# Attention masks as multiplications on DVE instead of matmuls on TensorE

### Which function is being tuned?

```python
def sdpa(q, k, v, mask):
    scores = jnp.einsum('bhqd,bhkd->bhqk', q, k) / np.sqrt(HD).astype(np.float32)
    scores = jnp.where(mask, scores, jnp.float32(-1e+30))
    probs = jax.nn.softmax(scores, axis=-1)
    return jnp.einsum('bhqk,bhkd->bhqd', probs, v)
...
causal = i[:, None] >= i[None, :]
...
diff = i[:, None] - i[None, :]
mask = (diff >= 0) & (diff < WIN)
...
x = x + global_latent_attn(rmsnorm(x, norm1_w), g_wq, g_kv_down, g_k_up, g_v_up, g_wo)
x = x + local_gqa_attn(rmsnorm(x, norm2_w), l_wq, l_wk, l_wv, l_wo)
```

### What was edited?

The mask matmuls go. The exponentials are taken of the unmasked scores, and DVE multiplies those of a masked unit by a tile of 0 and 1, in place, once ScalarE has written them. The products with the values wait for these multiplications where the unit is masked, and stand one unit later in TensorE's stream; the copies, sums, transposes and divisions behind them move by one unit too, and the last but one division of the second attention goes behind the loop.

```diff
-    put("negcausal", np.where(i[:, None] <= i[None, :], 0.0, NEG))
-    put("negband", np.where((i[None, :] - i[:, None] >= 0) & (i[None, :] - i[:, None] < WIN), 0.0, NEG))
+    put("causal", i[:, None] <= i[None, :])
+    put("band", (i[None, :] - i[:, None] >= 0) & (i[None, :] - i[:, None] < WIN))
...
 ScalarE
                         for q in range(T - 1):
-                            if i == ENDS[q] + 2:
+                            if i == ENDS[q] + 3:
                                 oparts_copy(q, P, ENDS[q])
...
-                        if b and g == 1:
+                        if b and g == 2:
                             oparts_copy(b - 1, LOCAL[b - 1][1], len(GLOBAL_UNITS) + 4 * b - 1)
...
 DVE
+                def mask(i, use, name, at, nq):
+
+                    v.wait_ge(evac.sem, evac.at(s, use + 1))
+                    p = probs[:, i % (3 * KVH), 0:J * nq].rearrange("p (j n) -> p j n", j=J)
+                    masked.inc(nc.vector.tensor_tensor(p, p, const(name)[:, at:at + nq].unsqueeze(1).to_broadcast([P, J, nq]), ALU.mult))
...
-                    for i in range(G):
+                    for i, (qt, g, kt) in enumerate(GLOBAL_UNITS):
+                        if kt == qt:
+                            mask(i, 12 + i, "causal", 0, P)
                         if i == 1:
                             gate_weights()
...
-                            if i == ENDS[q] + 4:
+                            if i == ENDS[q] + 5:
                                 divide(q, P)
-                            if i == ENDS[q] + 7:
+                            if i == ENDS[q] + 8:
                                 oT_copy(q * P, P)
...
                     for i, (b, g) in enumerate(LOCAL_UNITS):
-                        if b and g == 3:
-                            divide(b - 1, LOCAL[b - 1][1])
-                        if b >= 2 and g == 1:
+                        q0, nq, k0 = LOCAL[b]
+                        mask(i, 12 + G + 12 + i, "band", q0 - k0, nq)
+                        if b >= 2 and g == 0:
+                            divide(b - 2, LOCAL[b - 2][1])
+                        if b >= 2 and g == 2:
                             oT_copy(*LOCAL[b - 2][0:2])
                         if i in COMBINE_L:
                             combine()
...
                     while yused.n < 24:
                         combine()
+                    divide(len(LOCAL) - 2, LOCAL[-2][1])
                     oT_copy(*LOCAL[-2][0:2])
...
 TensorE
-                    if mask:
-                        m, at = mask
-                        for d in range(2):
-                            nc.tensor.matmul(dst[d], ident16[:, :], masks16[:, m, at:at + nq].unsqueeze(1).to_broadcast([P, J, nq]),
-                                             start=True, stop=False)
...
-                        if g == 0 and i:
-                            values_g(i - KVH)
+                        if g == 1 and i > 1:
+                            values_g(i - KVH - 1)
...
-                            if i == ENDS[q] + 3:
+                            if i == ENDS[q] + 4:
                                 if q == 0:
                                     pe.wait_ge(cwT_sb.sem, cwT_sb.at(s, 1))
                                 sum_parts(q, P)
-                            if i == ENDS[q] + 6:
+                            if i == ENDS[q] + 7:
                                 turn_out(q, q * P, P)
-                            if i == ENDS[q] + 9:
+                            if i == ENDS[q] + 10:
                                 project_out(q, wo_g, q + 1)
...
-                        if g == 0 and b:
+                        if g == 1 and b:
                             values_l(b - 1)
-                        if b and g == 2:
+                        if b and g == 3:
                             sum_parts(b - 1, LOCAL[b - 1][1])
-                        if b >= 2 and g == 0:
+                        if b >= 2 and g == 1:
                             turn_out(b - 2, *LOCAL[b - 2][0:2])
```

More of the change, by code:

```diff
@@ L34 @@
 BIG = 1.0e30
-NEG = -30000.0
 LIFT = 7.0
@@ L58 @@
                ("cos_l", T * HD), ("sin_l", T * HD // 2), ("nsin_l", T * HD // 2),
-               ("negcausal", P), ("negband", P), ("cos1", LEN), ("sin1", LEN), ("iota", E), ("base", E), ("tok", T), ("len", T), ("half", T), ("dump", SLOTS // P * 2),
+               ("causal", P), ("band", P), ("cos1", LEN), ("sin1", LEN), ("iota", E), ("base", E), ("tok", T), ("len", T), ("half", T), ("dump", SLOTS // P * 2),
                ("sum_parts", KVH * VD)]:
@@ L122 @@
 COMBINE_L = [6 + 2 * k for k in range(3 * T - EARLY)]
-LN_STEPS, VEC_STEPS, L_STEPS, SETUP_A, SETUP_B = 14, 90, 57, 11, 22
+LN_STEPS, VEC_STEPS, L_STEPS, SETUP_A, SETUP_B = 14, 90, 57, 9, 20
 def program(nc, a, out, seqs=SEQS, dbg=None):
@@ L150, in program @@
         ident16 = sb("ident16", [P, P], F16)
-        masks16 = sb("masks16", [P, 2, P], F16)
         lift = sb("lift", [P, 1])
@@ L333, in program @@
         values = Signal("values", 2)
+        masked = Signal("masked", T * KVH + len(LOCAL_UNITS))
         filled = Signal("filled", RING_USES)
@@ L656, in _ @@
             setup(nc.vector.tensor_copy(ident16[:, :], ident))
-            setup(nc.vector.tensor_copy(masks16[:, 0, :], const("negcausal")))
-            setup(nc.vector.tensor_copy(masks16[:, 1, :], const("negband")))
             setup(nc.vector.memset(lift[:, :], LIFT))
@@ L1189, in keep_warm, with scores, values_products @@
                     for _ in range(n):
-                        nc.tensor.matmul(b[:, :], ident16[:, :], masks16[:, 0, :].unsqueeze(1).to_broadcast([P, J, P]), start=True, stop=True)
-                def scores(g0, k_off, q0, nq, mask):
+                        nc.tensor.matmul(b[:, :], ident16[:, :], ident16[:, :].unsqueeze(1).to_broadcast([P, J, P]), start=True, stop=True)
+                def scores(g0, k_off, q0, nq):
                     use = filled.n
                     pe.wait_ge(evac.sem, evac.at(s, use + 2 - R))
-                    dst = [ring_at(use + d)[:, 0:J * nq] for d in range(2)]
-                    if mask:
-                        m, at = mask
-                        for d in range(2):
-                            nc.tensor.matmul(dst[d], ident16[:, :], masks16[:, m, at:at + nq].unsqueeze(1).to_broadcast([P, J, nq]),
-                                             start=True, stop=False)
                     for d in range(2):
                         rows = slice(32 * (g0 + d), 32 * (g0 + d) + 32)
[L1204 to L1209, removed]
+                        filled.inc(nc.tensor.matmul(ring_at(use + d)[:, 0:J * nq], QKT[rows, J, k_off:k_off + P], QKT[rows, 0:J, q0:q0 + nq],
+                                                    start=True, stop=True))
+                def values_products(first_slot, nq, vblk, blk, first, last):
                     for g in range(KVH):
@@ L1309, in scores_g @@
                         qt, g, kt = U[i]
-                        scores(g, kt * P, qt * P, P, (0, 0) if kt == qt else None)
+                        scores(g, kt * P, qt * P, P)
                     def values_g(i):
@@ L1315, in values_g @@
                             pe.wait_ge(oparts_sb.sem, oparts_sb.at(s, qt))
-                        values_products(i, 12 + i + KVH - 1, i % (3 * KVH), P, kt, qt, kt == 0, kt == qt)
+                        if kt == qt:
+                            pe.wait_ge(masked.sem, masked.at(s, KVH * (qt + 1)))
+                        else:
+                            pe.wait_ge(evac.sem, evac.at(s, 12 + i + KVH))
+                        values_products(i % (3 * KVH), P, kt, qt, kt == 0, kt == qt)
                     scores_g(0)
@@ L1366, in scores_l @@
                         q0, nq, k0 = LOCAL[b]
-                        scores(g, k0, q0, nq, (1, q0 - k0))
+                        scores(g, k0, q0, nq)
                     def values_l(b):
                         pe.wait_ge(oparts_sb.sem, oparts_sb.at(s, T + b))
-                        values_products(len(GLOBAL_UNITS) + KVH * b, 12 + len(GLOBAL_UNITS) + 12 + KVH * b + KVH - 1, KVH * b % (3 * KVH),
-                                        LOCAL[b][1], b, b, True, True)
+                        pe.wait_ge(masked.sem, masked.at(s, KVH * (T + b + 1)))
+                        values_products(KVH * b % (3 * KVH), LOCAL[b][1], b, b, True, True)
                     scores_l(0)
```

### Where does the old version spend its time?

The page is one execution under the profiler, slowest core; times in us unless marked ns, Lnnn a source line. Parts: engine busy times, 40 slices in busy tenths (PEclk is TensorE's granted clock), DMA queues, the critical chain, the costliest instruction groups (busy, mean ns, idle before and its releaser), DMA issues.

```text
span 2628.0 us, 45633 instructions
## 1 busy us (share of the span) xinstructions
PE 2250.6 (86%) x14822; PEld 1392.9 (53%) x14822; DVE 1187.3 (45%) x4584; ACT 1352.9 (51%) x2313; POOL 255.8 (10%) x262
## 2 busy tenths in 40 slices
PE   3899888888898989889898889989899898989954
PEld 1455555546455555655555464555645555564533
DVE  4334534635454463535446354453634346353542
ACT  2656554554655555465555546555464645546500
POOL 0000010101001010100101010010101001010035
PEclk9999999999999999999999999998999989899977
DMA  6000000000000000000000000000000000000002
GB/s 168 1 5 5 2 14 1 10 5 10 5 1 14 1 10 5 10 5 1 14 1 10 5 10 5 1 14 1 10 5 2 14 1 10 5 10 5 1 16 29
DMA packets 52758, 29.25 MB, mean 11 GB/s; under 512 B 16729, under 2 KB 49378, under 8 KB 52450
## 3 DMA queue, kind: packets, MB, share of 16 engines
q1 hardware_dynamic: 45538, 23.38, 3.2%
q0 software_dynamic: 6912, 2.18, 0.7%
HBM read 16.04 MB, written 10.63 MB: 10 GB/s over the span
## 4 chain that ended last, share of the span: by engine, by line
PE 60%; issue 18%; DVE 13%; ACT 4%; POOL 2%; DMA 1%; SPq 1%; POOLq 0%; DVEq 0%; ACTq 0%
PE bank L1176 16%; PE bank L1153 10%; PE bank L1211 6%; PE bank L1220 4%; PE bank L1204 4%; PE bank L1200 4%; PE bank L1190 3%; PE bank L1260 2%; PE bank L1298 2%; PE bank L1235 1%; ACT QKT L560 1%; PE bank L1120 1%; PE bank L1228 1%; PE bank L1289 1%; DMA out_dram<-hidT,add_at 1%
## 5 line engine op out<-in xcount | busy, mean ns | idle before, releaser
L1176 PE MATMUL bank<-w,hidT 128*128 128x128 f32 x4608 | 661.2, 284 | 36.1 <-DVE acc L859 33.3
L1176 PEld LDWEIGHTS bank<-w,hidT 128*128 128x128 f32 x4608 | 572.3, 192 | 179.2 <-issue 90.3
L568 ACT ACTIVATE probs<-bank,lift 128x512 f32<-128x512 f32 (+2 forms) x1024 | 582.6, 636 | 156.1 <-PE bank L1204 145.4
L550 ACT ACTIVATE hidT<-bank,b 128x512 f32<-128x512 f32 x576 | 369.9, 697 | 254.1 <-PE bank L1153 253.5
L859 DVE SCALAR_TENSOR_TENSOR acc<-bank,cw,acc 128x128 f32<-128x128 f32 x512 | 173.0, 348 | 525.5 <-PE bank L1176 352.6
L479 POOL TENSOR_TENSOR small<-small,consts 128x4 f32<-128x4 f32 x66 | 67.1, 1017 | 2085.4 <-DVE small L728 992.0
L1211 PE MATMUL bank<-probs,V 128*32 128x512 f32 (+2 forms) x2048 | 245.5, 551 | 0.0
L574 ACT ACTIVATE oparts<-bank 128x384 f32<-128x384 f32 (+2 forms) x160 | 82.0, 512 | 298.0 <-PE bank L1211 298.0
L1153 PE MATMUL bank<-xnT_hi,w_hi 128*128 128x512 f16 x576 | 235.1, 408 | 0.2
L1153 PE MATMUL bank<-xnT_hi,w_lo 128*128 128x512 f16 x576 | 233.3, 405 | 0.0
L1153 PE MATMUL bank<-xnT_lo,w_hi 128*128 128x512 f16 x576 | 231.1, 401 | 0.0
(11 more groups left out here) (199 smaller groups left out, 2654.6 us busy)
## 6 DMA issues: line engine op xcount, KB each, us to landing
x<-x_dram SPq DMA_DIRECT2D x17, 256.0 KB, 3.1
xn_d<-xn SPq DMA_DIRECT2D x16, 256.0 KB, 2.3
out_dram<-out_sb SPq DMA_DIRECT2D x16, 256.0 KB, 2.4
hidT<-in_L_ffn_w_dram SPq DMA_DIRECT2D x1, 2048.0 KB
slot_d<-entry,slot POOLq DMA_INDIRECT x128, 2.2
w_a<-in_L_ffn_W_dram SPq DMA_DIRECT2D x1, 1024.0 KB, 9.8
w_b<-in_L_ffn_V_dram SPq DMA_DIRECT2D x1, 1024.0 KB, 9.0
out_dram<-zero_rows_dram SPq DMA_DIRECT2D x1, 1024.0 KB, 10.8
```

Source lines behind the costliest of these rows:

```text
L550: evac.inc(nc.scalar.activation(hidT[:, k % 3, c, :], ring_at(evac.n)[:, :], ACT.Gelu, bias=b1[:, e, c:c + 1], scale=1.0 / W1_SCALE))
L568: evac.inc(nc.scalar.activation(probs[:, i % (3 * KVH), 0:n], b[:, 0:n], ACT.Exp, bias=lift[:, 0:1], scale=ATT_SCALE))
L1176: ins = nc.tensor.matmul(y, hidT[:, n % 3, c, t * P:(t + 1) * P], w2[:, e, c, :], start=(c == 0), stop=(c == HC - 1 and e != E))
```

### How fast was the old version?

| what | us |
|---|---|
| time, median of 3 runs | 2606.4 |
| the profiled execution's own time | 2629.81 |
| its span in the trace | 2628.0 |
| TensorE busy, matmuls | 2250.6 (86%) |
| ScalarE busy | 1352.9 (51%) |
| DVE busy | 1187.3 (45%) |
| mask matmuls, 640 of them, busy | 172.6 |
| one sequence's first attention, 674 to 712 us: TensorE, DVE, ScalarE busy | 36.12, 8.18, 26.18 of 38.00 |
| its second attention, 735 to 767 us: TensorE, DVE, ScalarE busy | 30.32, 9.07, 16.66 of 32.00 |

### What was predicted before the run?

TensorE was taken to set the pace in both attention stages. Removing mask matmuls saves 109 us over 16 sequences, delays give back 43, a net of 66 us: 2540 us, range 2490 to 2590.

### Faster or slower?

Slower: a run takes 1.3% more time than it did.

The changed kernel takes 2644.23 us (median of 4 runs, 2629.84 to 2652.02) against 2604.45 us before (median of 4): a ratio of 1.0133, 95% interval 1.0068 to 1.0198. On a second chip the ratio was 1.0095 (1.0051 to 1.0138). The change makes the kernel slower by about one per cent. Since the kernel before varies by itself, on two further chips from 2601 us at a granted clock of 0.962 to 2659 at 0.929, every ratio here is to the kernel before on the same chip, without executions more than 1.5% above the fastest of their kernel. The profiled executions happen to have the same span, 2628.0 us, so the two traces show what was exchanged for what, not the size of the loss.

The account below looks back on a forecast made before the run.

Parts of the forecast that it names:

- 2.7 back for waits on DVE: Both attention stages: late expert weights 0.9 us, stage ends about 1.0, held combines perhaps 0.8; 43 us in all.
- the pairs that were not counted: First attention's first two mask pairs, where ScalarE's exponentials set the start; in the second, eleven of twelve pairs' worth counted.
- The price of the masks on TensorE: Mask matmuls removed: 6 x 0.53 = 3.2 us in the first attention, 11 x 0.33 = 3.6 us in the second.
- a delay at the stage's end: Ends of both attention stages: a mask and a late division join the chain, about 1.0 us a sequence.
- The weights that come later: Start of the first attention: expert weights stand behind two masks, so the matmul waiting for them comes about 0.9 us later.
- Combines held on DVE: Attention stages: combines held behind masks on DVE stall TensorE for perhaps 0.8 us a sequence.
- The way to the other side that the prediction named: Some 16 second products per sequence each wait a 0.55 us mask: 141 us back, about 2668 us; slower by over 1%: 0.08.
- The masks on DVE: 640 DVE multiplications in the attention stages: about 0.69 us for 128x512, an estimated 0.55 us for 384-wide.

### Why was the prediction wrong?

The forecast was 2540 us, 66 us faster; measured were 2644 us against 2604.

**The main cause.** The masks of the first four units of the first attention, moved to DVE, cost more than all the others save. With those four alone put back as matmuls the kernel took 2561.44 us, the changed kernel on the same chip 2641.6: 80 us, and the ratio to the kernel before goes from 1.0095 to 0.9722. At this start TensorE has little to do: it waits for ScalarE's first exponentials, and the mask matmuls filled that time. DVE in turn must make four masks of 0.69 us and the weights of the experts before TensorE can go on. TensorE's gaps became 1.44 and 1.76 us long, where they had been 0.59 and 0.32, and, in fifteen of the sixteen sequences from the second gap on, its granted clock was 0.50 (1.2 of 2.4 GHz) for 6.8 us and more, in a stage that had had the full clock in every sequence; the same eight matmuls then took 1.87 us instead of 1.04. The stage took 40.80 us (41.01 on the chip of that run); 37.51 with the four put back. Of these 3.3 us a sequence 1.4 are waits and 1.9 the clock: with the same waits and dummy matmuls in the gaps it took 38.89, at the full clock. That is 53 us over sixteen sequences; the rest of the 80 lies in other stages, above all right behind the first attention, where there was less low clock as well.

**The step that failed: the clock was not a term of the sum.** The prediction took 6.8 us a sequence off TensorE's stream for the masks, gave 2.7 back for waits on DVE, and took matmuls to cost the same afterwards. By the traces all twenty pairs of masks are worth 8.2 us a sequence, and 5.1 came back as idle time: 1.0 more than the 2.7 and the 1.4 of the pairs that were not counted. What no term stood for is the clock: the time at half clock went from 12.9 to 20.7 us a sequence, up to 3.9 us of loss in each, or 62 us in all. The Trainium skill says in "TensorE: Matmul & The Clock Gate" (Loop structure matters more than you think) that the loop nest decides whether matmuls keep the fast clock, and that a long wait between them loses it. The trace agrees that waits lose it, by the two gaps and the 0.50 from the second of them on, though none here was longer than 1.76 us. The trace of the kernel before, too, had shown a mean granted clock of 0.95 in one sequence's second attention (735 to 767 us), and nothing was made of it.

**The price of the masks on TensorE: right, for the ones that were counted.** Six pairs at 0.53 us were to go, 3.2 us of the first attention; with the first two pairs left as matmuls the stage fell from 39.82 to 37.51 us, 2.3 us. Of the difference 0.55 us is a wait of its last products for their masks, a delay at the stage's end that the forecast also named. The first two pairs were rightly taken to bring nothing. What was missed is that taking them away costs.

**The weights that come later: right in size, wrong in weight.** 0.9 us was forecast; the matmul that needs them started 4.94 us into the stage instead of 3.95. Computing them ahead of the masks did not help: the kernel took 2664.14 us. The first products with the values then waited 1.39 us for their masks, and the clock was low for 13.4 us of the stage instead of 7.3, though the gap of 1.76 us was gone; why for so long stays open.

**Combines held on DVE: too small.** DVE's combine takes a product out of its bank, and TensorE's next one waits for it; 0.8 us a sequence was allowed for that. TensorE's idle time in the second attention went from 0.6 to 3.7 us. With the combine put ahead of mask, division and copy in the second attention that stage fell from 30.24 to 28.34 us, 1.9 us, and the kernel took 2602.59 us (ratio to before 0.9890, where the changed kernel has 1.0095). The trace shows the division ahead of the combine, waiting for TensorE's sums; it was moved there by the change together with the masks. The run moved the combine ahead of all three, so their shares were not told apart. The way to the other side that the prediction named, second products that wait for combines held behind masks, thus pointed at the smaller of two causes: with the change made in the second attention alone the kernel took 2623.5 us, a ratio of 0.9946 to before.

**The masks on DVE: right.** 0.69 and 0.55 us were assumed, 0.686 and 0.555 measured. The Trainium skill gives a formula for an fp32 add of two tensors in "VectorE: DVE Perf Modes" (The TRN2 errata), (N + 151) / 0.96 ns. For N of 512 and 384 that is an estimate of 691 and 557 ns, and the trace, 686 and 555 ns for a multiplication, agrees within 1%.

Left open: with the gaps filled by dummies the whole kernel gained only some 13 us on the changed one (2629.01 against 2641.6 on another chip; some 20 us by the ratios, 1.0018 and 1.0095), while the low clock came up in the second attention (6.8 us instead of 2.0). Where the clock falls next when one gap is closed could not be told from these runs. The four masks put back and the combine put ahead were not run together.

### What carries over to other kernels?

Work that fills an engine while it would wait anyway can be free, as the first mask matmuls were here; taking it away gained nothing and cost TensorE's clock. Move work off TensorE only where TensorE sets the pace, unit by unit: here twelve of the sixteen diagonal masks were worth moving and the first four were not. When work moves to an in-order engine, list what then stands behind it that another engine is waiting for, at the start of the stage above all, and read the granted clock stage by stage before and after.

### What did the runs show of the hardware?

- TensorE's clock fell to half with no gap in the stage longer than 1.76 us, and in the run with the weights moved ahead with none until then longer than 1.44. It cost 1.9 us of 40.80: with dummy matmuls in the gaps, and the same waits, the clock stayed at 1.00 and the stage took 38.89.
- The low clock can last while TensorE is busy: 0.51 over 16.5 us in which matmuls were busy 15.11 us, in the run with the weights moved ahead. The cause of its length was not found.
- The same kernel varies by its clock from execution to execution: the kernel before took 2601.32 us at a mean granted clock of 0.962 and 2629.18 us at 0.946 on one chip.
